# Two input-selected feed-forward steps: a 64-row first layer per image, a counted attention loop, and a next-step table

### What is the reference?

```python
def reference(x, ...):                       # x is (2, 32, 32, 64): B=2 images, C=64 channels
    x = x + _L0_conv_ref(_gn(x), ...)        # 7x7 neighbourhood attention, 4 heads
    t = _to_tokens(x)                        # (2, 1024, 64)
    t = t + _L1_attn_ref(_ln_t(t), ...)      # cosine attention over 1024 tokens
    t = t + _L1_ffn_ref(_ln_t(t), ...)
    return _from_tokens(t, x)

def _L1_ffn_ref(h, ...):                     # the part that the change touches
    def step(h, p):                          # p: the weights and masks of one of 33 steps
        op = jnp.argmax(h[0, 0, :NOPS])      # NOPS = 19, from the first token of the first image
        q = h @ p['wq'][op]; k = h @ p['wk'][op]; v = h @ p['wv'][op]
        attn = jax.nn.softmax(jnp.einsum('bqd,bkd->bqk', q, k) * scale, axis=-1)
        y = jnp.einsum('bqk,bkd->bqd', attn, v) @ p['wo'][op]
        h = jnp.where(p['am'][op], y, h)     # attention kept only where its mask is set
        z = jax.nn.relu(h @ p['w1'][op] + p['b1'][op]) @ p['w2'][op] + p['b2'][op]
        h = jnp.where(p['fm'][op], z, h)     # 64 -> 256 -> 64 feed-forward, likewise masked
        return (h, None)
    out, _ = jax.lax.scan(step, h, xs)       # 33 steps
```

### What does the change do?

The attention branch becomes a counted loop over the 8 query tiles on TensorE, ScalarE and VectorE, in place of 16 unrolled bodies. The first layer's weights `w1` are no longer zero-padded and copied: a DMA puts them in place, and each image's product takes its own 64 rows. The weight record comes in two DMAs, `w1` and the rest; the first waits until the last product with the old `w1` is done. The ReLU work is split anew: 5 tiles of a step on ScalarE (6 before), 3 on VectorE (2 before), and ScalarE also writes the second half of `H`. The next step's key is read from a table, `best`, of the next step for every op: `max`, a compare with the maximum, a minimum and a scaling; the table is prepared anew after each decision by `past_steps` and `steps_ahead`, which work on 19 x 33 elements in one partition. The matmul `keep_clock(1)` at the end of a feed-forward step goes.

```diff
--- before.py
+++ after.py
...
+OF_OP = 4096
+WORD = 1 << 18
...
-        "masks": np.stack([i["L1_ffn_attn_mask"].reshape(-1), i["L1_ffn_ffn_mask"].reshape(-1)])[None],
+        "masks": np.stack([i["L1_ffn_attn_mask"].T.reshape(-1), i["L1_ffn_ffn_mask"].T.reshape(-1)])[None],
+        "keys": (OF_OP * np.arange(NOPS, dtype=np.float32)[:, None] + 4 * np.arange(NB, dtype=np.float32)[None]).reshape(1, -1),
...
-        w1z = sb("w1z", [128, B, HID])
+        stage = sb("stage", [128, NREC - HID])
+        w1 = sb("w1", [128, HID])
...
-            return eng.snap(reg, min_val=0, max_val=4 * NB - 1)
+            return eng.snap(eng.snap(reg, min_val=0, max_val=WORD - 1) % OF_OP, min_val=0, max_val=OF_OP - 1)
...
-            with sp.While(lambda: sp.snap(key) < 4 * NB):
+            with sp.While(lambda: sp.snap(key) % OF_OP < 4 * NB):
                 k = pending(sp, key)
-                op = sp.value_load(ix8[0:1, 0:1], min_val=0, max_val=NOPS - 1)
+                op = sp.snap(sp.snap(key) // OF_OP, min_val=0, max_val=NOPS - 1)
                 row = sp.snap((k // 4) * NOPS + op, min_val=0, max_val=NB * NOPS - 1)
                 with sp.If((k // 2) % 2 == 1):
-                    sp.dma_start(stage[:, :], rec[bass.ds(row, 1), :, :].rearrange("u p w -> (u p) w")).then_inc(d_w, 16)
+                    done = sp.snap(nf)
+                    sp.wait_ge(pe_zb[1], done * 4 + 1)
+                    sp.dma_start(w1[:, :], rec[bass.ds(row, 1), :, 0:HID].rearrange("u p w -> (u p) w")).then_inc(d_w1, 16)
+                    sp.wait_ge(rest_live, done + 1)
+                    sp.dma_start(stage[:, :], rec[bass.ds(row, 1), :, HID:NREC].rearrange("u p w -> (u p) w")).then_inc(d_wr, 16)
...
-                hold(sp, w_live, sp.snap(nf) + 1)
-                hold(sp, rest_live, sp.snap(nf) + 1)
...
-                    pe.wait_ge(dve_aqkv, done + 1)
-                    for u in range(B * NT):
-                        b, t = u // NT, u % NT
-                        if u:
-                            pe.wait_ge(act_ap, done * (B * NT) + u)
-                        for j in range(NQ):
-                            ins = nc.tensor.matmul(bank(j), aq[C * b:C * b + C, 128 * t:128 * t + 128],
-                                                   ak[C * b:C * b + C, HALF * j:HALF * j + HALF], start=True, stop=True)
-                        ins.then_inc(pe_asc, 1)
-                        pe.wait_ge(dve_apn, done * (B * NT) + u + 1)
-                        for kt in range(NT):
-                            ins = nc.tensor.transpose(bank(2, 2)[:, 128 * kt:128 * kt + 128],
-                                                      ap_[:, 128 * kt:128 * kt + 128], ident)
-                        ins.then_inc(pe_atr, 1)
-                        pe.wait_ge(dve_apt, done * (B * NT) + u + 1)
-                        for kt in range(NT):
-                            ins = nc.tensor.matmul(bank(4, 2)[C * b:C * b + C, 128 * t:128 * t + 128],
-                                                   av[:, 128 * kt + C * b:128 * kt + C * b + C],
-                                                   apt[:, 128 * kt:128 * kt + 128], start=kt == 0, stop=kt == NT - 1)
+                    hold(pe, dve_aqkv, done + 1)
+                    with pe.Fori(0, NT):
+                        tiles = pe.snap(nt)
+                        hold(pe, dve_aqs, tiles + 1)
+                        for b in range(B):
+                            hold(pe, act_ap, tiles * B + b + 1)
+                            for j in range(NQ):
+                                ins = nc.tensor.matmul(bank(j), aqs[C * b:C * b + C, :],
+                                                       ak[C * b:C * b + C, HALF * j:HALF * j + HALF], start=True, stop=True)
+                            ins.then_inc(pe_asc, 1)
+                            hold(pe, dve_apn, tiles * B + b + 1)
+                            for kt in range(NT):
+                                ins = nc.tensor.transpose(bank(2, 2)[:, 128 * kt:128 * kt + 128],
+                                                          ap_[:, 128 * kt:128 * kt + 128], ident)
+                            ins.then_inc(pe_atr, 1)
+                            hold(pe, dve_apt, tiles * B + b + 1)
+                            if b == 0:
+                                hold(pe, dve_ao, tiles + 1)
+                            for kt in range(NT):
+                                ins = nc.tensor.matmul(bank(4)[C * b:C * b + C, 0:128],
+                                                       av[:, 128 * kt + C * b:128 * kt + C * b + C],
+                                                       apt[:, 128 * kt:128 * kt + 128], start=kt == 0, stop=kt == NT - 1)
                         ins.then_inc(pe_ao, 1)
-                    pe.wait_ge(dve_ao, done + 1)
+                        pe.reg_add(nt, nt, 1)
+                    hold(pe, dve_ao, pe.snap(nt) + 1)
...
                     done = pe.snap(nf)
                     have = pe.snap(hv)
-                    def hidden(j, b, mc):
-                        nc.tensor.matmul(bank(4 * j + 2 * b + mc), w1z[:, b, 128 * mc:128 * mc + 128],
-                                         H[:, HALF * j:HALF * j + HALF], start=True, stop=True).then_inc(pe_z, 1)
+                    def hidden(j, mc):
+                        for b in range(B):
+                            nc.tensor.matmul(bank(4 * j + 2 * mc + b), w1[C * b:C * b + C, 128 * mc:128 * mc + 128],
+                                             H[C * b:C * b + C, HALF * j:HALF * j + HALF],
+                                             start=True, stop=True).then_inc(pe_zb[b], 1)
                     def new_state(j, mc):
@@ -778,50 +791,39 @@
                         if mc == 1:
                             ins.then_inc(pe_h, 1)
-                    pe.wait_ge(act_h, 1)
-                    pe.wait_ge(h_ready, have - 1)
-                    pe.wait_ge(w_live, done + 2)
+                    hold(pe, h_half[0], have)
+                    hold(pe, d_w1, done * 16 + 16)
                     for mc in range(2):
-                        ins = nc.tensor.matmul(token0[:, mc:mc + 1], w1z[:, 0, 128 * mc:128 * mc + 128], H[:, 0:1],
+                        ins = nc.tensor.matmul(token0[:, mc:mc + 1], w1[0:C, 128 * mc:128 * mc + 128], H[0:C, 0:1],
                                                start=True, stop=True)
                     ins.then_inc(pe_z0, 1)
-                    hidden(0, 0, 0)
-                    hidden(0, 0, 1)
+                    hidden(0, 0)
                     hold(pe, rest_live, done + 2)
                     pe.wait_ge(act_z0, done + 1)
                     for kc_ in range(2):
                         nc.tensor.matmul(row0, z0[:, kc_:kc_ + 1], w2l[:, kc_, :], start=kc_ == 0, stop=False)
-                    nc.tensor.matmul(row0, b2l[0:C, :], ident[0:C, 0:C], start=False, stop=True).then_inc(pe_row, 1)
-                    hidden(0, 1, 0)
-                    hidden(0, 1, 1)
-                    pe.wait_ge(act_z, done * 6 + 3)
-                    new_state(0, 0)
-                    pe.wait_ge(h_ready, have)
-                    hidden(1, 0, 0)
-                    pe.wait_ge(act_z, done * 6 + 4)
-                    new_state(0, 1)
-                    hidden(1, 1, 0)
-                    hidden(1, 1, 1)
+                    nc.tensor.matmul(row0, b2l[:, :], ident[:, 0:C], start=False, stop=True).then_inc(pe_row, 1)
+                    hidden(0, 1)
+                    hold(pe, h_half[1], have)
+                    hidden(1, 0)
                     hold(pe, decided, pe.snap(n) + 2)
-                    hidden(1, 0, 1)
-                    pe.wait_ge(act_z, done * 6 + 5)
-                    pe.wait_ge(dve_z, done * 2 + 1)
-                    new_state(1, 0)
-                    pe.wait_ge(act_z, done * 6 + 6)
-                    pe.wait_ge(dve_z, done * 2 + 2)
-                    new_state(1, 1)
-                    keep_clock(1)
+                    hidden(1, 1)
+                    for j in range(NQ):
+                        for mc in range(2):
+                            pe.wait_ge(act_z, done * 5 + 2 * j + mc + 1 + (j == 1 and mc == 1))
+                            if (j, mc) != (1, 1):
+                                pe.wait_ge(dve_z, done * 3 + 2 * j + mc + 1)
+                            new_state(j, mc)
                     pe.reg_add(nf, nf, 1)
-                    pe.reg_add(hv, hv, NQ)
+                    pe.reg_add(hv, hv, 1)
                 pe.reg_add(n, n, 1)
                 hold(pe, decided, pe.snap(n) + 1)
                 pe.reg_load(key, ctl[0:1, 0:1])
             have = pe.snap(hv)
             for j in range(NQ):
-                pe.wait_ge(act_h, 1)
-                pe.wait_ge(h_ready, have + (j - 1))
+                pe.wait_ge(h_half[j], have)
                 for t in range(4 * j, 4 * j + 4):
                     ins = nc.tensor.transpose(bank(2 + j)[:, 128 * (t % 4):128 * (t % 4) + 128],
```

(166 more changed lines are left out.)

66 lines of the change are left out of this document (33 added, 33 removed).

### Where does the old version spend its time?

How to read it: one execution, slowest core, us unless ns; L and a number is a source line. 1 busy time by engine, 2 the same in 40 slices (tenths; PEclk the granted TensorE clock), 3 DMA queues, 4 the chain that set the end, 5 groups by cost and what they waited for, 6 DMA issues and landing times.

```text
span 199.9 us, 3365 instructions
## 1 busy us (share of the span) xinstructions
PE 168.4 (84%) x1066; PEld 90.9 (45%) x1066; DVE 127.4 (64%) x431; ACT 107.8 (54%) x265; POOL 43.1 (22%) x49
## 2 busy tenths in 40 slices
PE   0799898999999996789899999799594999329993
PEld 0438665677687573458443535133331433023231
DVE  6676998689798949890772577996993024200153
ACT  2367699888665256588888468371103242303410
POOL 8924002001630718500000000657130000000000
PEclk9999999999999999999999999999979589955999
DMA  5600000000000000000000000000100001000002
GB/s 166 179 36 3 3 2 5 0 0 0 5 0 2 3 0 2 0 0 3 0 0 0 0 0 3 0 0 2 40 0 7 3 0 41 7 7 0 0 3 105
DMA packets 3049, 3.13 MB, mean 16 GB/s; under 512 B 1873, under 2 KB 2130, under 8 KB 3026
## 3 DMA queue, kind: packets, MB, share of 16 engines
q1 hardware_dynamic: 3026, 2.83, 4.8%
HBM read 2.30 MB, written 0.52 MB: 14 GB/s over the span
## 4 chain that ended last, share of the span: by engine, by line
PE 57%; DVE 18%; ACT 11%; issue 9%; DMA 2%; DVEq 1%; ACTq 1%; SPq 0%
PE PS L770 10%; PE PS L487 9%; PE PS L648 9%; PE PS L517 8%; PE PS L624 6%; ACT prob L895 3%; PE PS L776 3%; DVE bst L1111 2%; PE PS L464 2%; PE PS L634 2%; DVE sim L1204 2%; ACT big L917 2%; DMA prob<-in_x_chan_dram 2%; DVE mv L1114 2%; PE PS L451 1%
## 5 line engine op out<-in xcount | busy, mean ns | idle before, releaser
L895 ACT ACTIVATE prob<-sneg,nmax 128x224 f32<-128x224 f32 x64 | 30.1, 472 | 7.0 <-DVE nmax L1070 6.8
L487 PE MATMUL PS<-kT,big 128*128 128x224 f32 x128 | 31.0, 372 | 1.2 <-DVE nmax L1070 1.2
L1070 DVE CUSTOM_DVE_ANT_0 sneg<-PS,bias 128x224 f32<-128x224 f32 x64 | 22.0, 383 | 6.0 <-PE PS L487 4.5
L487 PEld LDWEIGHTS PS<-kT,big 128*128 128x128 f32 x128 | 22.1, 189 | 4.9 <-DVE nmax L1070 2.9
L770 PE MATMUL PS<-att,w1z 128*128 128x512 f32 x32 | 20.4, 769 | 0.0
L517 PE MATMUL PS<-probT,vbd 128*64 128x64 f32 (+7 forms) x228 | 17.0, 283 | 1.2 <-DVE probT L1088 1.2
L1088 DVE STREAM_TRANSPOSE probT<-prob 128x896 f32<-128x896 f32 (+1 forms) x20 | 17.9, 912 | 0.0
L997 ACT ACTIVATE big<-PS,live 128x512 f32<-128x512 f32 x12 | 8.2, 687 | 17.6 <-PE PS L770 17.6
L451 PE MATMUL PS<-srest 128*128 128x512 f32 x32 | 17.2, 664 | 0.5 <-DVE sd L1235 0.5
L648 PE MATMUL PS<-sim,gnT 128*64 128x512 f32 x32 | 15.1, 598 | 1.6 <-DVE vbd L1210 1.6
L648 PE MATMUL PS<-probT,gnT 128*64 128x512 f32 x32 | 15.0, 601 | 0.4 <-DVE vbd L1210 0.4
(11 more groups left out here) (149 smaller groups left out, 306.9 us busy)
## 6 DMA issues: line engine op xcount, KB each, us to landing
prob<-in_x_chan_dram SPq DMA_DIRECT2D x2, 256.0 KB, 3.0
xtok<-in_x_tok_dram SPq DMA_DIRECT2D x1, 512.0 KB, 7.5
out_dram<-cen SPq DMA_DIRECT2D x2, 256.0 KB, 2.1
stage<-in_rec_dram SPq DMA_DIRECT2D x2, 193.5 KB, 2.4
srest<-in_rest_dram SPq DMA_DIRECT2D x1, 369.0 KB, 6.7
sfirst<-in_first_dram SPq DMA_DIRECT2D x1, 261.0 KB, 3.5
sim<-in_rpb_dram SPq DMA_DIRECT2D x4, 52.0 KB, 4.0
m<-in_masks_dram SPq DMA_DIRECT2D x1, 1.2 KB
```

Source lines behind the costliest of these rows:

```text
L487: ins = nc.tensor.matmul(bank(RING[r % 3])[:, 256 * b:256 * b + WIN], qbd[:, r, b, :, :].rearrange("p h w -> p (h w)"), kT[:, IMG * first_ ...
L895: nc.scalar.activation(prob[:, i // 4 % 3, WIN * (i % 4):WIN * (i % 4) + WIN], sneg[:, i % 4, :], ACT.Exp, scale=-1.0, bias=nmax[:, i:i + ...
L1070: v.tensor_tensor_reduce(out=sneg[:, i % 4, :], in0=bank((2, 3, 7)[r % 3])[:, 256 * (i % B):256 * (i % B) + WIN], in1=bias[:, d:d + KW, :] ...
```

### How fast was the old version?

| | us |
|---|---|
| time, median of 3 runs | 201.38 (199.25 to 202.65) |
| the profiled execution's own time | 201.83 |
| its span in the trace | 199.9 |
| PE / DVE / ACT / POOL busy | 168.4 / 127.4 / 107.8 / 43.1 |

### What was predicted before the run?

TensorE was taken to bound each of the two serial feed-forward steps, with idle gaps between. Savings of 5.5 (gaps), 9 (products) and 2 (decisions and ends), less 1 (table), made about 15.5 us: 186 us, 180 to 194 in 8 of 10.

### What happened to the run time?

The edit saved 9.3% of the run time.

The changed kernel takes 181.11 us (median of 10 runs, 180.75 to 186.04) against 200.5 us before (median of 10 runs, 198.49 to 202.65). The ratio is 0.907, 95% interval 0.903 to 0.911: 19.4 us faster by the medians, 17.8 to 19.5 us by the interval of the ratio. The profiled execution itself took 183.49 us, 2.4 us more than that median.

The account below looks back on a forecast made before the run.

Parts of the forecast that it names:

- the sign: Whole kernel: faster by over 2%, chance 0.94; within 2% 0.04, slower by over 2% 0.02.
- the first cause: Ahead of both feed-forward steps: TensorE idles for the jump over unrolled attention; a short loop saves 1.5 and 4 us.
- The 64-row products: First layer of each step: the two images' 64-row products overlap, saving 4 to 5 us a step.
- The decision: In each step: one dependent instruction and one register read shorter, saving nearly 1 us.
- the table's first preparation: Ahead of the second half's copy to H: some 2.5 us delaying the first step's remaining weights, 1 us showing.
- decisions and ends: Both steps: shorter decisions, nearly 1 us each, and ends without the extra matmul, half a microsecond; summed as 2 us.
- The product term: First-layer products of both steps, overlapping as 64-row pairs: 9 us saved in the sum.
- the gap term: TensorE's idle time ahead of the two steps, shortened by the loop: 5.5 us saved in the sum.
- The way to the other side: Both steps: row pairs do not overlap, TensorE stays at half clock, gaps kept: 212 us; slower by over 2%, chance 0.02.

### Why was the prediction right, and which of its terms were not?

The time of 181.1 us lies within the 180 to 194 us that were given, and the sign and the first cause were right. The single figure, 186 us, was 5 us too high, and none of the larger terms of its sum was well sized.

**The main cause: short code between the steps.** The prediction took TensorE's idle times ahead of the two steps, 3.19 and 6.60 us, for the jump over an unrolled attention branch that is never executed with these inputs. That was right. With only that branch turned into a counted loop, and all else of the kernel before in place, the time was 186.0 us. That is 14.5 us less than the 200.5 us before. Beside it, however, the kernel before had a median of 198.0 us, by which the gain is 12.0 us, and three of its seven executions took 193.4 to 193.8 us, by which it is 7.4 us. By the two medians it is the largest part of the 19.4 us. With the branch unrolled again on all three engines in the changed kernel, and nothing else altered, the time was 189.8 us against 181.1, and TensorE stood idle 4.08 and 5.31 us ahead of the steps.

That the engine waits there for its instructions is argued from the traffic on the instruction queues. The trace of the kernel before has, over the last 8 us ahead of TensorE's restart at 178.86 us, three packets on them, at about 171.8, 175.6 and 178.6 us; the last is there just before the first product. From 143 us on, this is the traffic on the busier one: before, up to that restart,

```profile
q8 instruction: 6, 0.10, 1.4%
```

and after, up to the second step's start at 165.3 us,

```profile
q8 instruction: 2, 0.03, 0.5%
```

(packets, MB, share of the 16 DMA engines). The Trainium skill, page "Runtime: NRT & Kernel Launch", section "Instruction fetch mechanics", says that a taken branch to a target outside the instructions already held makes the engine wait for a DMA of the target page. At the second entry the trace agrees: 7.04 us of idle TensorE with fetches inside, 0.62 us and no packet between 161 and 165.3 us once the branch is short. With the branch unrolled on all three engines, the second gap has three packets, the last some 0.5 us before TensorE's restart; with TensorE's branch alone unrolled, the second entry has none and a gap of 0.63 us. The first gap of the kernel before fits less well: no packet lies in its last 2.4 us, and the next one, at 155.4 us, comes just after the restart at 155.21 us. So the length of the skipped code is shown as the cause, by removing and restoring it; how it takes effect is not shown.

**Its size was wrong: 5.5 us were predicted, and it was 7.4 to 14.5, by what it is compared with.** Two steps failed. First, I expected part of the idle time to stay; all but 0.6 us of each went, 9.0 us in place of 5.5. Second, I left out what the idle time does to TensorE's clock. In the kernel before, each step began at a granted clock of 0.50 (1.2 GHz), after 3.2 and 7.0 us of idle TensorE. With the loop alone, TensorE waits 0.3 and 0.6 us, the clock is 1.00 (2.4 GHz) throughout, and a step takes 12.6 us in place of 15.5 and 15.7: 6 us more. In that kernel, idle time ahead of a burst of products was paid twice, as waiting and as half speed behind it. The Trainium skill, page "TensorE: Matmul & The Clock Gate", section "What's actually happening", describes such a gate between these two rates, set by how busy TensorE has been; the trace agrees with the direction, by the clocks just given. In the changed kernel the same gaps were paid once: with the branch unrolled again the gaps grew by 8.2 us and the time by 8.7 us, since its steps run in part at half clock even with short gaps, for the reason given under the decision below.

**The 64-row products: right in kind, 9 us predicted, 4.1 measured.** Products of the two images on separate 64 rows do run at the same time. At full clock one instruction takes 589 ns with 64 rows and 592 ns with 128, but twelve of them took 2.85 us in pairs and 5.42 us over 128 rows. With the 128-row products put back the changed kernel took 185.2 us in place of 181.1. The Trainium skill, page "TensorEngine Tiling (Array Packing)", section "Theoretical Speedup", gives up to two times for a dimension of 64 or less; the trace agrees, with 1.9. The term was mis-sized because I priced the first products at half clock, 3.76 us for two, a cost that the closed gaps take away by themselves. Besides, the pair ahead of the first token's row is hidden: TensorE waits there anyway. And the shorter products give part of their gain back: in the profiled execution of the changed kernel TensorE waited 2.59 us at that row and the twelve instructions of the first step then took 5.49 us at a clock of 0.50; with 128-row products it waited 1.73 us and kept a clock of 1.00.

**The decision: shorter, but not worth what was predicted, and its table a loss.** The prediction gave nearly 1 us a step for the shorter decision. From the start of the maximum to the end of the write of the key it did go from 1.98 to 0.93 us, but with the longer decision put back into the changed kernel TensorE waited for it only 0.23 and 0.40 us. The prediction put the table's first preparation at 2.5 us, of which 1 us would show, and the rest hidden. The preparation took 2.65 us (148.63 to 151.27), and it held up the copy of the rest of the weights; TensorE stood idle 2.59 us for it and then ran at a clock of 0.50. With the decision of before and no table, the kernel took 179.0 us, 2.1 us less, at a clock of 1.00, and its first step 9.0 us in place of 14.0. With two unused products in that wait and the table kept, it took 180.0 us, also at 1.00, with a first step of 11.1 us. So the prepared table is a loss here, and by the lengths of the first step a good part of that loss is the clock. The 2.1 and 1.1 us by the medians are from separate sets of runs, and no larger than the some 2 us by which the kernel before differs between such sets; the steps show the loss more surely, though in an execution of the changed kernel that was slower than most.

**Why the total came out near.** Predicted were 5.5 for the gaps, 9 for the products, 2 for decisions and ends (by the prediction's own terms, 1 and half a microsecond a step, it should have been 3), less 1. Measured one at a time, and from different kernels: 12.0 or 14.5 for the loop, 4.1 for the pairs, and 2.1 lost to the table, together 14.0 or 16.5 of 19.4 us. The product term was too large and the gap term too small, in part by the same clock effect, so the errors partly cancelled, and it is partly luck that the total came within 5 us. Some 3 to 5 us are left for what no run isolated: w1 put in place by its own DMA, the new split of the ReLU work, ScalarE's write of half the state, and differences between sets of runs.

**The way to the other side did not occur.** It needed 64-row products that do not overlap and TensorE at half clock through both steps. The pairs overlapped, and half clock showed for some 7 us around the first step's products and some 3 us of the second step (worked out from the granted clock in windows of 5 us from 150 us on: 0.93, 0.50, 0.89, 0.80, 0.86). Its sum was also too small: sixteen products at 1.88 us in place of the 20.4 us that they took before, and 4.2 us of second layer a step doubled, make each step some 9 us longer, not 6, which is 218 us and not 212.

### What carries over to other kernels?

Look for idle time of TensorE marked as issue at the head of a loop body, and ask how much code lies between the branch and its target: a branch that is never taken still costs when it is long, here 12.0 of 198.0 us by the medians of runs side by side, with its clock effect. Price such a gap twice, once as waiting and once as the slower products behind it, unless those are slow for another reason, and do not count a slow stretch again in another term. When products get shorter, look at whether the waits between them now leave TensorE idle for so long that the clock falls. Work that shortens a latency by 1 us by preparing 2.65 us of tables is only free where nothing waits behind the preparation: check the first pass, not only the loop.

### What was not expected of the hardware?

TensorE's branch unrolled alone brought back only the first gap in the profiled execution (5.21 and 0.63 us); with ScalarE's and VectorE's branches long as well, the second came too (4.08 and 5.31 us). The kernels with long branches also vary more: 192.8 to 202.7 us for the kernel before and 183.8 to 191.8 us with TensorE's branch alone unrolled, against 185.8 to 186.3 us for the kernel before with short loops. Of the kernel before, the executions of 192.8 to 193.8 us had a granted clock of 0.970 to 0.973 over the whole span, and the slower ones beside them 0.946 to 0.966. This fits fetches that sometimes come in time and sometimes do not, but the one profile of each kernel does not show it. With all three branches unrolled the four times lay within 1.5 us, and the changed kernel itself, with its short loops, ranged from 180.8 to 186.0 us.
